# Selective-scan and attention kernel: reciprocal before the maximum, one drive on GpSimd, LayerNorm centred by a TensorE product

### Which function is being tuned?

```python
def mamba_block(...):                      # 4 layers, DI = 256 channels, DS = 16 states
    dt = softplus(...)
    dA = exp(dt[..., None] * A)
    dBu = dt[..., None] * Bm[:, :, None, :] * xi[..., None]
    h = da * h + dbu                       # scan over the positions
    y = einsum('bes,bs->be', h, c) + xi * Dp
    return (y * silu(z)) @ op_w
...
def _ln(x, g, b):
    m = jnp.mean(x, axis=-1, keepdims=True)
    v = jnp.var(x, axis=-1, keepdims=True)
    return (x - m) * jax.lax.rsqrt(v + EPS) * g + b
x = _attn(_ln(x, g1, b1), _ln(x, g1, b1), Wq1, Wk1, Wv1, Wo1, bo1) + x      # softmax, 16 heads of 64
x = _attn(_ln(x, g2, b2), context, Wq2, Wk2, Wv2, Wo2, bo2) + x
x = _geglu_ff(_ln(x, g3, b3), Wp, bp, Wf, bf) + x
```

### What was edited?

In the loop over heads VectorE issues the reciprocal of head h before the maximum of head h + 2. In the last step of the scan GpSimd drives piece 8 too, between the C products of pieces 5 and 6, and ScalarE writes that piece's decays to PSUM, after `fin_out`. In the attention phase a centring matrix `cm` = I - J/P (J is all ones) is built once; a product with it gives x minus its mean in PSUM. ScalarE squares that and VectorE scales it from there; the variance goes to the other half of the bank, and VectorE's centring is gone. The LayerNorm inside the scan phase is as it was.

```diff
+LAST_POOL_PIECES = (2, 4, 8, 10)
+BY_POOL = [U * NP + i for U in range(STEPS) for i in (LAST_POOL_PIECES if U == STEPS - 1 else POOL_PIECES)]
+BY_DVE = [n for n in range(STEPS * NP) if n not in BY_POOL]
...
-                for i in range(2 if U == 0 else 1, 7):
+                for i in range(2 if U == 0 else 1, 6):
                     times_c(U, i)
+                if by_pool(U, 8):
+                    drive(U, 8)
+                times_c(U, 6)
...
             fin_square(0)
             residual(STEPS - 2)
-            decay(STEPS - 1, 8)
             fin_deviation(0)
...
             fin_out()
+            decay(STEPS - 1, 8)
             for n in range(4):
                 heads_out(n)
...
-                drive(U, 8)
+                if not by_pool(U, 8):
+                    drive(U, 8)
                 drive(U, 9)
...
-            def mean(which, b):
+            def centre(which, b):
...
-                nc.tensor.matmul(bR[:, 0:S], ones[:], X[:, b], start=True, stop=True).then_inc(mean_sum, 1)
+                nc.tensor.matmul(bR[:, 0:S], cm[:], X[:, b], start=True, stop=True).then_inc(xc_done, 1)
...
-                nc.tensor.matmul(bR[:, 0:S], ones[:], xsq[:, b], start=True, stop=True).then_inc(var_sum, 1)
+                nc.tensor.matmul(bR[:, S:2 * S], ones[:], xsq[:, b], start=True, stop=True).then_inc(var_sum, 1)
...
             def square(which, b):
-                act.wait_ge(xc_ready, ln(which, b) + 1)
-                nc.scalar.activation(xsq[:, b], xc[:, b], ACT.Square).then_inc(sq_ready, 1)
+                act.wait_ge(xc_done, ln(which, b) + 1)
+                nc.scalar.activation(xsq[:, b], bR[:, 0:S], ACT.Square).then_inc(sq_ready, 1)
...
-            def centre(which, b):
-                dve.wait_ge(mean_sum, ln(which, b) + 1)
-                nc.vector.scalar_tensor_tensor(xc[:, b], bR[:, 0:S], -1.0 / P, X[:, b],
-                                               ALU.mult, ALU.add).then_inc(xc_ready, 1)
...
-                nc.vector.scalar_tensor_tensor(xc[:, b], xc[:, b], vec[:, V_G + which:V_G + which + 1], rs[:, b],
+                nc.vector.scalar_tensor_tensor(xc[:, b], bR[:, 0:S], vec[:, V_G + which:V_G + which + 1], rs[:, b],
                                                ALU.mult, ALU.mult).then_inc(scaled, 1)
...
+            nc.vector.scalar_tensor_tensor(cm[:], ones[:], -1.0 / P, eye[:], ALU.mult, ALU.add).then_inc(cm_set, 1)
             maximum(0)
             rmsnorm(1)
             maximum(1)
             for h in range(NH2):
+                inverse(h)
                 if h + 2 < NH2:
                     maximum(h + 2)
-                inverse(h)
                 if h >= 1:
                     probs_out(h - 1)
-                if h == 1:
-                    centre(0, 1)
```

More of the change, by code:

```diff
@@ L42 @@
 SELECTED = (0, 1, 5)
-DVE_PIECES = tuple(i for i in range(NP) if i not in POOL_PIECES)
-NPOOL, NDVE = len(POOL_PIECES), len(DVE_PIECES)
+LAST_POOL_PIECES = (2, 4, 8, 10)
+BY_POOL = [U * NP + i for U in range(STEPS) for i in (LAST_POOL_PIECES if U == STEPS - 1 else POOL_PIECES)]
+BY_DVE = [n for n in range(STEPS * NP) if n not in BY_POOL]
 BC = 2 * NS
@@ L179, in drives, with by_pool @@
         def drives(U, i):
-            return U * NDVE + DVE_PIECES.index(i) + 1
+            return BY_DVE.index(U * NP + i) + 1
         def pdrives(U, i):
-            return U * NPOOL + POOL_PIECES.index(i) + 1
+            return BY_POOL.index(U * NP + i) + 1
+        def by_pool(U, i):
+            return U * NP + i in BY_POOL
         def flat(t, n):
@@ L221, in b_rows @@
                     if f >= 1:
-                        if NG + g in POOL_PIECES:
+                        if by_pool(f - 1, NG + g):
                             sp.wait_ge(pdrive_done, pdrives(f - 1, NG + g))
@@ L307, in drive @@
                 if k >= PRING:
-                    before = (k - PRING) // NPOOL * NP + POOL_PIECES[(k - PRING) % NPOOL]
-                    pool.wait_ge(scan_done, before + 1)
+                    pool.wait_ge(scan_done, BY_POOL[k - PRING] + 1)
                 nc.gpsimd.tensor_tensor(dB[:, k % PRING, 0:n], Bb[:, n0:n0 + n, :],
@@ L418, in front_out @@
                     act.wait_ge(dtu_ready, (f - 1) * NH)
-                    act.wait_ge(dA_ready, (f - 1) * NDVE)
-                    act.wait_ge(pdA_ready, (f - 1) * NPOOL)
+                    act.wait_ge(dA_ready, drives(f - 2, NP - 1))
+                    act.wait_ge(pdA_ready, pdrives(f - 2, NP - 2))
                 for h in range(NH):
@@ L436, in decay @@
                 act.wait_ge(proj_evac, U * NU + U_DT + h + 1)
-                if i in POOL_PIECES:
+                if by_pool(U, i):
                     act.wait_ge(scan_done, U * NP + i - 1)
@@ L444, in decay @@
                     if k >= RING:
-                        before = (k - RING) // NDVE * NP + DVE_PIECES[(k - RING) % NDVE]
-                        act.wait_ge(scan_done, before + 1)
+                        act.wait_ge(scan_done, BY_DVE[k - RING] + 1)
                     dst, ready = dA[:, k % RING, 0:n], dA_ready
@@ L956, in attention_phase @@
         hsq, hrs = sb("hsq", [P, S]), sb("hrs", [P, S])
+        cm = sb("cm", [P, P])
         xc, xsq, rs = sb("xc", [P, B, S]), sb("xsq", [P, B, S]), sb("at_rs", [P, B, S])
@@ L979, in attention_phase @@
                                                                      "x_ready"))
-        mean_sum, xc_ready, sq_ready, var_sum = (sem(n) for n in ("mean_sum", "xc_ready", "sq_ready", "var_sum"))
+        cm_set, xc_done, sq_ready, var_sum = (sem(n) for n in ("cm_set", "xc_done", "sq_ready", "var_sum"))
         ln_done, rs_ready, scaled, xn_ready = (sem(n) for n in ("ln_done", "rs_ready", "scaled", "xn_ready"))
@@ L1059, in rms @@
                 nc.tensor.matmul(bW[:, 0:S], ones[:], hsq[:], start=True, stop=True).then_inc(h_sum, 1)
-            def mean(which, b):
+            def centre(which, b):
                 if which == 0:
+                    pe.wait_ge(cm_set, 1)
                     pe.wait_ge(x_ready, b)
@@ L1250, in beside @@
                 if h == 0:
-                    mean(0, 1)
+                    centre(0, 1)
                 if h == 1:
@@ L1258, in beside @@
                 if h == HEADS + 11:
-                    mean(1, 0)
+                    centre(1, 0)
                 if h == HEADS + 14:
@@ L1291, in _ @@
             context_vw(0)
-            mean(1, 1)
+            centre(1, 1)
             ctransposes(0)
@@ L1307, in _ @@
             ctransposes(4)
-            mean(2, 0)
+            centre(2, 0)
             ctransposes(5)
@@ L1317, in _ @@
             gate(0, 1)
-            mean(2, 1)
+            centre(2, 1)
             value(0, 0)
@@ L1335, in rsqrt_mean @@
                 act.wait_ge(summed, i + 1)
-                nc.scalar.activation(r, src[:, 0:S], ACT.Ln, bias=eps[:], scale=1.0 / P).then_inc(logged, 1)
+                nc.scalar.activation(r, src, ACT.Ln, bias=eps[:], scale=1.0 / P).then_inc(logged, 1)
                 act.wait_ge(logged, i + 1)
@@ L1340, in square @@
             def square(which, b):
-                act.wait_ge(xc_ready, ln(which, b) + 1)
-                nc.scalar.activation(xsq[:, b], xc[:, b], ACT.Square).then_inc(sq_ready, 1)
+                act.wait_ge(xc_done, ln(which, b) + 1)
+                nc.scalar.activation(xsq[:, b], bR[:, 0:S], ACT.Square).then_inc(sq_ready, 1)
             def deviation(which, b):
-                rsqrt_mean(ln(which, b), rs[:, b], bR, var_sum, ln_done, rs_ready)
+                rsqrt_mean(ln(which, b), rs[:, b], bR[:, S:2 * S], var_sum, ln_done, rs_ready)
             def q_out(n):
@@ L1398, in gelu @@
                                          bias=vec[:, V_BP + FC + c:V_BP + FC + c + 1]).then_inc(gelu_done, 1)
-            rsqrt_mean(0, hrs[:], bW, h_sum, h_ln, h_rs)
+            rsqrt_mean(0, hrs[:], bW[:, 0:S], h_sum, h_ln, h_rs)
             for h in range(NH2):
@@ L1552, in _ @@
                     residual(0, wo_done, 1, V_BO, wo_evac)
-                if h == HEADS + 13:
-                    centre(1, 0)
             probs_out(NH2 - 1)
@@ L1565, in _ @@
             vw_out(0)
-            centre(1, 1)
             sums(3)
@@ L1578, in _ @@
             sums(7)
-            centre(2, 0)
             scale_shift(2, 0)
             residual(1, co_half, 4, V_BO + 1, co_evac)
-            centre(2, 1)
             scale_shift(2, 1)
```

### Where does the old version spend its time?

One profiled execution on the slowest core, in us unless ns is written; L12 is line 12 of the kernel. 1 busy time (PEld: TensorE's weight loads), 2 busy tenths in 40 slices (PEclk: granted clock), 3 DMA queues, 4 the chain that ended last, 5 costly groups with the idle time before them and its releaser, 6 DMA issues. The chain is left out here.

```text
span 414.8 us, 5308 instructions; the slowest of 8 cores (412.4 to 414.8 us)
## 1 busy us (share of the span) xinstructions
PE 373.7 (90%) x1646; PEld 247.3 (60%) x1646; DVE 344.6 (83%) x374; ACT 275.8 (66%) x636; POOL 291.1 (70%) x190
## 2 busy tenths in 40 slices
PE   8927999999999999999999978899899999988896
PEld 4514565566565665656656656687466555646675
DVE  2489989999999999999999999994666787567824
ACT  3598499498498498498588678642856455435543
POOL 2058999999999999999999798774344455413300
PEclk9966999999999999999999989899999999999999
DMA  5489299199398099189077679100800000000000
GB/s 105 143 209 265 51 253 270 33 217 272 82 244 254 6 213 267 31 216 261 34 187 237 197 216 284 53 1 5 275 2 0 2 1 2 0 2 0 1 2 25
DMA packets 22903, 50.96 MB, mean 123 GB/s; under 512 B 3126, under 2 KB 11930, under 8 KB 22876
## 3 DMA queue, kind: packets, MB, share of 16 engines
q1 hardware_dynamic: 22876, 50.63, 45.2%
HBM read 48.99 MB, written 1.64 MB: 122 GB/s over the span
## 5 line engine op out<-in xcount | busy, mean ns | idle before, releaser
L323 POOL TENSOR_TENSOR hs<-hs,Cb 128x960 f32<-128x960 f32 (+1 forms) x96 | 180.7, 1911 | 13.3 <-DVE hs L627 11.7
L827 PE MATMUL psY<-hs,eye 128*128 128x320 f32 (+1 forms) x512 | 143.6, 429 | 0.0
L627 DVE TENSOR_TENSOR_SCAN hs<-dA,psB 128x960 f32<-128x960 f32 (+1 forms) x72 | 130.5, 1838 | 0.7 <-ACT dA L451 0.6
L827 PEld LDWEIGHTS psY<-hs,eye 128*128 128x128 f32 x512 | 98.8, 195 | 36.9 <-issue 4.1
L451 ACT ACTIVATE dA<-dt,A 128x319 f32<-128x319 f32 x184 | 86.5, 547 | 0.0
L607 DVE TENSOR_TENSOR psB<-Bb,psV 128x960 f32<-128x960 f32 (+1 forms) x70 | 67.7, 997 | 1.1
L1041 POOL TENSOR_TENSOR pr<-pr,rinv 128x512 f32<-128x512 f32 x32 | 33.3, 1042 | 41.9 <-DVE rinv L1487 41.8
L311 POOL TENSOR_TENSOR dB<-Bb,dtu 128x960 f32<-128x960 f32 x24 | 53.4, 2223 | 4.0 <-DMA Bb<-bc_rows 4.0
L627 DVE TENSOR_TENSOR_SCAN hs<-psB,dB 128x960 f32<-128x960 f32 x24 | 51.6, 2151 | 0.8 <-ACT psB L451 0.5
L1358 ACT ACTIVATE pr<-at_S,nmax 128x256 f32<-128x256 f32 x64 | 29.8, 474 | 18.7 <-DVE nmax L1481 18.7
L1493 DVE COPY prT<-at_T 128x512 f32<-128x512 f32 x32 | 22.0, 687 | 20.9 <-PE at_T L1128 20.8
(11 more groups left out here) (190 smaller groups left out, 515.5 us busy)
## 6 DMA issues: line engine op xcount, KB each, us to landing
Bb<-bc_rows SPq DMA_DIRECT2D x38, 480.0 KB, 8.4
Cb<-bc_rows SPq DMA_DIRECT2D x30, 480.0 KB, 12.6
Cb<-bc_rows SPq DMA_DIRECT2D x10, 384.0 KB, 11.4
Bb<-bc_rows SPq DMA_DIRECT2D x7, 160.0 KB, 9.9
big<-in_ip SPq DMA_DIRECT2D x8, 128.0 KB, 5.6
big<-in_cw SPq DMA_DIRECT2D x2, 512.0 KB, 6.4
wo<-in_wo SPq DMA_DIRECT2D x2, 512.0 KB, 6.4
G<-g_rows SPq DMA_DIRECT2D x2, 512.0 KB, 6.4
```

Of the source, the lines that this page charges most:

```text
L323: nc.gpsimd.tensor_tensor(hs[:, r, 0:n, t0:], hs[:, r, 0:n, t0:], Cb[:, U % 2, n0:n0 + n, t0:], ALU.mult).then_inc(z_done, 1)
L627: nc.vector.tensor_tensor_scan(hs[:, (U * NP + i) % HRING, 0:n].rearrange("p n t -> p (n t)"), decays, drive, 0.0, ALU.mult, ALU.add).then ...
L827: last = nc.tensor.matmul(psY[:, t0:T], eye[:], hs[:, (U * NP + i) % HRING, m, t0:], start=False, stop=(n0 + m == NS - 1))
```

### What were the times without the change?

| what | value |
|---|---|
| median of 3 runs | 418.68 us |
| profiled execution, its own time | 416.65 us |
| profiled execution, span of the slowest core | 414.8 us |
| spans of the 8 cores | 412.4 to 414.8 us |
| TensorE (PE) busy | 373.7 us, 90% |
| VectorE (DVE) busy | 344.6 us, 83% |
| ScalarE (ACT) busy | 275.8 us, 66% |
| GpSimd (POOL) busy | 291.1 us, 70% |
| granted TensorE clock, mean of the 8 cores' records | 0.975 to 0.979 |

### Faster or slower?

The edit saved 0.7% of the run time.

The changed kernel takes 414.96 us (median of 8 runs, 413.71 to 416.48), the kernel before, run again beside it, 417.69 us (median of 8, 416.07 to 419.35). The ratio is 0.993, 95% interval 0.9906 to 0.9953: faster by about 2.7 us. The forecast was 415.6 us.

The account below looks back on a forecast made before the run. The prediction took three stages with three different limits, each part priced by itself: 2.5 (reciprocal) + 0.6 (LayerNorm) + zero (last step) = 3.1 us off 418.68 gives 415.6 us, within 414.3 to 417.5.

Parts of the forecast that it names:

- The reciprocal: Attention loop: reciprocal moved 0.61 us forward ends TensorE's waits of 3.1 us but 0.4; 2.7 us, expected 2.5 us.
- LayerNorm: Attention phase: squaring straight from the product removes VectorE's 0.42 us centring and a handoff; 0.6 us in all.
- The first of the two: LayerNorm where TensorE stands 0.53 us before the variance product: claimed to gain 0.5 us.
- the second: The LayerNorm after that, with other TensorE products in the gap: claimed to gain about 0.1 us.
- The last step: Last scan step: one drive less on VectorE looks like 1.1 us, but TensorE has almost no gap; zero, give or take 0.3.
- the decay that now stands ahead of an evacuation: Last scan step: late decay of piece 8 before a projection's first evacuation, claimed to cost 0.2 us, won back later.
- The sum: Whole kernel: 2.5 + 0.6 = 3.1 us off 418.68 gives 415.6 us, the last step counted as zero.

### Why was the prediction right, and where a step of it missed?

The main cause of the measured outcome, 2.7 us less (ratio 0.993), is the reciprocal ahead of the maximum. With that swap alone the loop over heads (from the start of the attention phase to the first scores of the cross-attention) fell from 79.46 to 76.53 us on all cores, and nothing else moved. The kernel took 413.55 us where the one before took 417.68 us; of that difference the loop explains 2.9 us, and the interval of the ratio, 2.8 to 5.3 us less, allows it.

**The reciprocal: right in its mechanism, a little small.** The forecast said that GpSimd's scaling, and with it TensorE, stands behind a reciprocal that VectorE reaches 0.61 us later than it could, and that moving it wins back all waits but 0.4 us of the longest: 2.7 us, expected 2.5. The waits went from 3.1 to 0.4 us, just that; the loop gained 2.93 us. Most of the 0.2 us beyond the listed waits comes from reading a wait off the list: the listed times of neighbouring products overlap, so a wait costs more than its idle time. In the steady part a pair of heads went from 3.76 to 3.25 us, 0.51 us, where the listed wait was 0.46. The sums that the reciprocal needs are not ready well before everywhere: VectorE now waits for exponentials 3.7 us in six places, all in the first third of the loop. TensorE does not feel it, as the scores run two pairs ahead. In the steady part the maximum waits 0.29 us for the scores even so.

**LayerNorm: right in kind, short in size.** 0.6 us were expected behind the loop (0.5 for one, 0.1 for the next), and with the centring product alone that stretch fell from 43.41 to 42.54 us, 0.87. The stretch runs from the first scores of the cross-attention to the closing additions. The first of the two gave its 0.5 us: from its mean product to its variance product took 393.97 - 392.30 = 1.67 us, and now takes 393.64 - 392.47 = 1.17 us. The mis-sized term is the second, 0.1 us. TensorE before, then with the whole change:

```profile
400.65 0.59 PE L1068 MATMUL at_R<-X,ones 128*128 128x256 f32 x2
401.08 1.03 PE L1216 MATMUL at_S<-XN,wp 128*128 128x256 f32 x4
402.21 0.70 PE L1072 MATMUL at_R<-xsq,ones 128*128 128x256 f32 x2
...
404.83 1.13 PE L1216 MATMUL at_R<-XN,wp 128*128 128x256 f32 x4 [1.06 <-DVE XN L1468]
```

```profile
400.32 0.59 PE L1076 MATMUL at_R<-X,cm 128*128 128x256 f32 x2
...
401.62 0.59 PE L1080 MATMUL at_R<-xsq,ones 128*128 128x256 f32 x2
...
404.13 1.13 PE L1224 MATMUL at_R<-XN,wp 128*128 128x256 f32 x4 [1.06 <-DVE XN L1471]
```

From its first product to the feed-forward product that waits for it took 404.83 - 400.65 = 4.18 us before and 404.13 - 400.32 = 3.81 us after: 0.37 us. In the kernel before, the products ahead of the variance product seemed to end only just before it, at 402.11 (their start at 401.08 and 1.03 us of listed time). But these listed times overlap too: one such group of four products follows another after 0.86 us, so the variance product could have started near 401.94, 0.27 us earlier. The other 0.1 us lies just behind: TensorE's next product followed 0.54 us after the variance product (at 402.75), and now follows after 0.43 us (at 402.05).

**The last step: the step that failed.** The forecast was zero, give or take 0.3 us, since TensorE has no gap there; it put 0.2 us on the decay that now stands ahead of an evacuation. The last step, taken from its last product of sums of squares to the start of the attention phase, went from 21.6 to 22.6 us in the mean: 1.3 to 1.4 us lost on six of eight cores and nothing on two. That part of the change alone, without the other two, gave the same long step on five cores. TensorE was full only as long as ScalarE's evacuations came in time. The forecast kept VectorE's durations as they were, and one did not stay: the scaling of 0.47 us, whose two tensor operands both lie in SBUF, was handed a GpSimd operation to run against and took 2.03 us, up to that operation's end. By way of the scan behind it, the decay that waits for the scan and the evacuation that stands behind the decay, that held TensorE 1.66 us. With one operand of the scaling in PSUM, and nothing else changed, it took 0.47 us on all cores and the last step 21.42 us. That is 0.2 us under the kernel before, where one core in eight shows 21.4 us as well, so the drive on GpSimd, with the decay in its new place, is worth about 0.2 us there once the collision is out. With the late decay moved behind two evacuations and the collision left in, the last step took 22.0 to 22.4 us on the cores that collide: the gap of 1.66 us was gone, but TensorE waited up to 0.93 us for VectorE a little later, so the decay's place is one way by which the long scaling reaches TensorE and not the only one.

The Trainium skill, page "SBUF — State Buffer", section "SBUF: two separate sides", says that VectorE and GpSimd share one pair of ports under an exclusive lock: a VectorE operation with two SBUF inputs and a GpSimd operation that reads SBUF shut each other out for a whole instruction, whichever comes first. These traces agree on both sides: 2.03 us for the scaling where the drive was first, 2.40 in place of 2.22 us for the drive where the scaling was first (there the scaling took 0.64 us, beside the tail of an earlier GpSimd product), and 0.47 and 2.23 us with one operand in PSUM.

The trace of before had the sign of it. The other operation of this kind in the last step, with two SBUF operands as well, fell among GpSimd's work and took 1.60 us for the same 128x256 on the profiled core (0.77 to 1.89 us over the eight):

```profile
261.36 1.60 DVE L634 SCALAR_TENSOR_TENSOR X<-H,vec,rs 128x256 f32<-128x256 f32 x1
...
268.50 0.47 DVE L643 SCALAR_TENSOR_TENSOR xn<-xn,vec,rs 128x256 f32<-128x256 f32 x1
```

**The sum.** 2.9 + 0.9 - 1.0 = 2.8 us by the stretches, against 3.1 forecast and 2.7 measured. That the total came out near is partly luck: the two gains together were set 0.7 us too low and a loss of 1.0 us was left out, and the two errors nearly cancel. With the last step put back the kernel took 413.54 us, with one operand in PSUM 413.11 us; both are under the whole change's 414.96 us, with intervals that overlap its own, so that they are better is shown by the last step's stretch and not by the times.

### What carries over to other kernels?

Where a loop's slow engine waits for a small result, look at what the engine in between does first: an operation that is needed two rounds later may stand ahead of one that is needed now, and here two lines exchanged were worth more (2.9 us) than the operation removed from each LayerNorm (0.9 us). Before work goes to GpSimd, list the VectorE operations that read two SBUF operands in that stretch: here one grew from 0.47 to 2.03 us, up to the end of the GpSimd operation, and one operand in PSUM was the remedy. And "this engine has no gap" holds only while what feeds it keeps its times; where one late operation stands in order ahead of the feed, price the wait and not only the operation.

### What did the runs show of the hardware?

- The collision is a race that each core settles for itself: in the same execution the scaling took 2.03 us on six cores and 0.64 us on two, and with the last step's part alone five and three. A profile of one core can miss it.
- The LayerNorm of the attention phase shows the collision a second time, on all 8 cores. Its first scaling, inside the loop, took 0.71 to 0.72 us in the kernel before, with two tensor operands in SBUF, when GpSimd's scaling of probabilities was under way at its start. With the centring product alone, so with one operand in PSUM, it took 0.47 to 0.48 us beside the same GpSimd operation. With the reciprocal moved alone, so with both operands in SBUF, that operation had ended before, and it took 0.47 to 0.48 us too.
- Elsewhere VectorE reading the product from PSUM in place of SBUF costs the LayerNorm's scaling nothing (0.47 to 0.49 us both ways), and ScalarE's square took 0.37 to 0.39 us from PSUM against 0.42 us from SBUF.
